# Relational attention: exponentials of the weights made ahead of those of the decays, masking by kind ahead of the selection of scores, copies of the products between

## The chip, the cores and the metric

One core of one Trainium2 chip runs the whole program. The metric is the device time of one execution in microseconds (us); several executions are made and the median is given. Engines are called PE (TensorE), DVE (VectorE), ACT (ScalarE), POOL (GpSimd) and SP (SyncE).

## The reference, cut to what matters

Four graph layers follow one another on 3,125 nodes with 64 features and 100,000 edges sorted by their target. The change touches the third, relational attention, which runs twice with different weights:

```python
def _rgat_conv(x, src, dst, etype, W, Q, K, b):
    xw = jnp.einsum('ni,rio->rno', x, W)
    qn = jnp.einsum('rno,roh->rnh', xw, Q)
    kn = jnp.einsum('rno,roh->rnh', xw, K)
    alpha = jax.nn.leaky_relu(qn[etype, dst] + kn[etype, src], NEG_SLOPE)
    amax = jax.ops.segment_max(alpha, dst, num_segments=n)
    ex = jnp.exp(alpha - amax[dst])
    denom = jax.ops.segment_sum(ex, dst, num_segments=n)
    attn = ex / (denom[dst] + 1e-16)
    out_j = xw[etype, src].reshape(-1, H, hc // H)
    agg = jax.ops.segment_sum(attn[:, :, None] * out_j, dst, num_segments=n)
    return agg.reshape(n, hc) + b
```

There are 8 kinds of edges (relations) and H = 4 heads of 16 features.

## The kernel before, in words

The edges lie 784 to a partition, in order of their target. The softmax and the sum over a target's edges are made as running scans along the edges of a partition, with a running maximum. An edge's step multiplies what has been summed so far by a **decay** (the exponential of the old maximum less the new one, or nothing where a new target starts) and adds the edge's row times its **weight** (the exponential of the score less the maximum).

The 784 edges are worked in 28 halves of 28 edges (`n = BIGB = 28`, half `u = 2b + h`), two halves to a turn of a loop on each engine; the last turn stands behind the loop. For each half:

- **POOL** fetches 23 of the 28 source rows, one indirect DMA for each (`block_rows`, L578), into `gath`, which holds two halves. It starts on half u+2 when ACT has counted `rows_free` for half u.
- The other 5 rows (`ATTN.n`) are made without POOL. DVE writes one-hot tiles (`one_hot`, L1348, 25 for a half, ring of 5), PE picks the sources with them (`pick_sources`, L783, into `psH`), two halves ahead. ACT copies them twice side by side (L1044), PE turns them (`turn_sources`, L794), DVE masks them by kind (`mask_kinds`, L1513, 8 instructions), PE multiplies by the weights of the kinds (`transform_kinds`, L804), ACT copies the products to SBUF (L1061, twice), PE turns them back (`straighten`, L814) and ACT lands them in `gath` (L1067).
- The targets' scores of half u+1 come by a DMA into `qx`, which SP issues right behind the store of half u-1 (L469, L471), when ACT has turned the runs of that half. During half u ACT turns them into PSUM (`turn_scores`, L1078) and spreads the marks of the scan (L1080). DVE scans them (L1359, four pieces), and selects each edge's kind (L1571 to L1580: copy the last column, one-hot of the kind, multiply, reduce). After the multiplication DVE counts `q_free`, and ACT may write the next half's scores over them.
- ACT turns the gathered rows (`turn_rows`, L1088). DVE makes the scores, the running maximum, what the exponentials are to be taken of, and counts `scores_ready`. ACT makes the decays' exponentials, spread over 68 columns (L1093), then the weights' (L1096). DVE multiplies rows by weights (four L1266 on `msgs`, one for each head), scans four times with the decays (L1359 on `rows`), and ACT turns the result for the store (`turn_runs`, L1104).

Every engine works its own list in order. Two lists matter here. ACT's half is: turn the next half's scores, turn this half's rows, exponentials, take the next half's products, next sources, turn the runs. PE picks one-hots 0 to 4 of half u+2, makes the product by kind of half u+1, picks 5 and 6, turns the product back, and picks 7 to 24. Since the ring of one-hots holds five, DVE's one-hot 12 waits until PE has used number 7. PE's number 7 stands behind the turning back.

DVE writes one-hots in between its own work: four with the scans of the target's scores, one after the reduce, five after the mask, two after each of the four multiplications, seven among the last scans.

Of the kernel before, what the change touches and what calls it, by code (L numbers as in the profile page):

```python
# [120 lines left out]
def gnn(nc, t):  # L121
    ctx = ExitStack()
    with ctx:
# [320 lines left out]
        def bc(ap, shape):  # L444
            return ap.to_broadcast(shape)
# [495 lines left out]
        def _(act):  # L941
# [109 lines left out]
                act.sem_inc(gathering, 1)  # L1051
                load_kind(v, u + 1)

            def take_transformed(v, u, h, bias=None):

                for k, out in enumerate(transformed):
                    act.wait_ge(kinds_done, u * 2 + k + 1)
                    some = v.part(k)
                    out = out[0:v.W, 0:some.stop - some.start]
                    if bias is None:  # L1060
                        ins = nc.scalar.activation(across[0:v.W, some], out, ACT.Copy)  # L1061
                    else:
                        ins = nc.scalar.activation(across[0:v.W, some], out, ACT.Identity, bias=bias)
                    ins.then_inc(across_ready, 1)
                act.wait_ge(straightened, u + 1)
                act.wait_ge(msgs_free, u + 1)
                nc.scalar.activation(gath[:, h, BIGB - v.n:, 0:v.W], psO[0][:, 0:v.n * v.W].rearrange(  # L1067
                    "p (j f) -> p j f", j=v.n), ACT.Copy).then_inc(picked_in, 1)
                act.wait_ge(picked_in, u + 1)

            def relational_attention(key):
                a, v, qv, rv = RGAT, ATTN, dst_scores(RGAT.QW), run_rows(RGAT.W, BIGB)

                def turn_scores(b, h):
                    act.wait_ge(spread_in[h], b * 16 + 16)
                    act.wait_ge(q_free, b * 2 + h + 1)
                    act.sem_inc(gathering, 1)
                    nc.scalar.activation(q_by_column[:, :, :, 1:].rearrange("p i c j -> p j i c"),  # L1078
                                         qv[:, h].rearrange("p j (i c) -> p j i c", i=2), ACT.Copy).then_inc(q_turned, 1)
                    nc.scalar.activation(by_column(stay_flat)[:, :, 1:],  # L1080
                                         bc(cont[:, cols(b, h, BIGB)].unsqueeze(1), [P, a.QW, BIGB]),
                                         ACT.Copy).then_inc(q_turned, 1)

                def turn_rows(b, h):
                    act.wait_ge(rows_in[key][h], (b + 1) * 16 * (BIGB - v.n))
                    act.wait_ge(picked_in, b * 2 + h + 1)
                    act.sem_inc(gathering, 1)
                    nc.scalar.activation(gath_turned[:, :, :, :], gath[:, h, :, 0:F].rearrange(  # L1088
                        "p j (k d) -> p k d j", k=a.H), ACT.Copy).then_inc(rows_turned, 1)

                def weights(b, h):
                    act.wait_ge(scores_ready, b * 2 + h + 1)
                    nc.scalar.activation(by_head(decay_flat)[:, :, :, 1:],  # L1093
                                         bc(decay[:, :, :].unsqueeze(2), [P, a.H, a.D1, BIGB]),
                                         ACT.Exp).then_inc(msgs_ready, 1)
                    nc.scalar.activation(by_head(msgs_flat)[:, :, a.D, 1:].rearrange("p k j -> p j k"), expo[:, :, :],  # L1096
                                         ACT.Exp).then_inc(msgs_ready, 1)
                    act.wait_ge(rows_turned, b * 2 + h + 1)
                    act.sem_inc(rows_free, 1)
                    act.sem_inc(msgs_free, 1)  # L1100

                def turn_runs(b, h):
                    act.wait_ge(runs_scanned, b * 2 + h + 1)
                    nc.scalar.activation(rv[:, h, :, 0:a.A].rearrange("p j c -> p c j"), by_column(rows_flat)[:, :, 1:],  # L1104
                                         ACT.Copy).then_inc(runs_turned, 1)
                    act.wait_ge(runs_turned, b * 2 + h + 2)
                    act.sem_inc(block_done[h], 1)

                def half(b, h, hots, more):
                    u = b * 2 + h  # L1110
                    if more:
                        turn_scores(b + h, 1 - h)
                    turn_rows(b, h)
                    weights(b, h)
                    if more:
                        take_transformed(v, u + 1, 1 - h)
                    if hots:
                        next_sources(v, u + 2)
                        take_sources(v, u + 2)
                    turn_runs(b, h)  # L1120

                act.wait_ge(q_first_ready, 1)
                act.sem_inc(runs_turned, 1)
                act.sem_inc(msgs_free, 2)
                first_sources(v, 4)
                next_sources(v, 0)
                take_sources(v, 0)
                turn_scores(0, 0)
                take_transformed(v, 0, 0)
                next_sources(v, 1)  # L1130
                take_sources(v, 1)
                with act.Fori(0, pairs(BIGB) - 1) as b:
                    for h in range(2):
                        half(b, h, True, True)
                half(pairs(BIGB) - 1, 0, False, True)
                half(pairs(BIGB) - 1, 1, False, False)
                act.wait_ge(near_in, 16 * (HALVES + 1))
                act.wait_ge(kind_in, 16 * (HALVES + 1))
                attention_ends(a)
# [120 lines left out]
        def _(dve):  # L1260
# [272 lines left out]
            def relational_attention(key):  # L1533
# [15 lines left out]
                def attend(b, h, hots, more):  # L1549
# [15 lines left out]
                    for c in range(0, a.QW, a.R):  # L1565
# [2 lines left out]
                        q = q_flat[:, i, at:at + a.R * LED]  # L1568
                        st.do(scan(q, stay_flat[:, some], q, 0.0, ALU.mult, ALU.add))
                        one_hots(1)  # L1570
                    st.add(V.tensor_copy(qlast[:, :].rearrange("p (i c) -> p i c", i=2), q_by_column[:, :, :, n]))  # L1571
                    tt(one_of, bc(iota_f[:, 0:REL].unsqueeze(2), [P, REL, n]),
                       bc(extra_now[:, :].unsqueeze(1), [P, REL, n]), ALU.is_equal)
# [4 lines left out]
                    st.wait()  # L1578
                    dve.sem_inc(q_free, 1)
                    st.do(V.tensor_reduce(expo[:, :, :], q_picked.rearrange("p k r j -> p j k r"), AX.X, ALU.add))  # L1580
                    one_hots(1)
                    if more:
                        mask_kinds(v, u + 1)
                    one_hots(RING)

                    dve.wait_ge(landed[h], (b + 1) * 16 * (n - v.n))
# [15 lines left out]
                    st.add(V.tensor_copy(by_column(msgs_flat)[:, :, 0], by_column(rows_flat)[:, :, n]))  # L1602
                    copy(maxrun[:, :, 0:1], maxrun[:, :, n:])

                    dve.wait_ge(msgs_ready, u * 2 + 2)
                    dve.wait_ge(rows_turned, u + 1)
                    dve.sem_inc(gathering, 1)
                    m4 = by_head(msgs_flat)[:, :, :, 1:]
                    for k in range(a.H):
                        tt(m4[:, k, 0:a.D, :], gath_turned[:, k, :, :], bc(m4[:, k, a.D:, :], [P, a.D, n]), ALU.mult)  # L1610
                        one_hots(2)
                    dve.wait_ge(runs_turned, u + 1)
                    dve.sem_inc(gathering, 1)
                    for k in range(a.H):
# [448 lines left out]
```

## Time and profile before

| | |
|---|---|
| Median of 3 runs | 7883.36 us (7879.08 to 7894.72) |
| The profiled execution's own time | 7876.85 us |
| Its span, first to last instruction | 7875.1 us |
| Busy: PE, DVE, ACT, POOL | 5080.5, 6079.5, 2205.9, 5312.0 us |
| Mean granted clock of PE | 0.824 |
| First relational attention, from its first half to its last scan | 4948 to 5861 us |
| Second | 6005 to 6907 us |

The span is the time between the first and the last instruction; 1.75 us of the execution's time lie outside it. A row of the profile that names an engine, a line and a tile is one group of instructions. "Idle before" with an arrow says how long the engine had stood still and who released it.

### The profile page before, as it was taken

How to read it: one execution, taken by the hardware profiler on the slowest of the kernel's cores; microseconds unless marked ns; L12 is line 12 of the kernel's file. 1: busy time of each engine (PE TensorE's matmuls, PEld its weight loads, DVE VectorE, ACT ScalarE, POOL GpSimd, SP SyncE). 2: the span in 40 equal slices, each digit the busy share in tenths (PEclk: the TensorE clock that was granted, in tenths of full speed). 3: DMA queues.
4: the chain of work that ended last, by engine and by line, in shares of the span. 5: the costliest groups of instructions: out<-in, count | busy, mean ns of one | idle time of the engine just before them, and what ended most of it. 6: DMA issues, size and time to landing. Idle time of an engine off the chain costs nothing.

```text
span 7875.1 us, 297693 instructions
## 1 busy us (share of the span) xinstructions
PE 5080.5 (65%) x120793; PEld 4485.9 (57%) x121017; DVE 6079.5 (77%) x17879; ACT 2205.9 (28%) x4874; POOL 5312.0 (67%) x5039
## 2 busy tenths in 40 slices
PE   3766566765677747676477765766636666548874
PEld 3766456764677637676476753545424544436663
DVE  6877678886788868888588876888866888847775
ACT  0100023332233323333133331444432444401110
POOL 4677667773677727777277763777756777647776
PEclk9888788887888878888788887877768777779997
DMA  2233235442455524454144542333323333323332
GB/s 98 72 83 77 71 119 172 173 172 84 142 173 173 172 72 154 172 173 170 56 170 173 173 167 70 80 89 89 89 73 98 91 91 90 91 68 86 93 88 70
DMA packets 302008, 908.83 MB, mean 115 GB/s; under 512 B 115863, under 2 KB 116840, under 8 KB 272280
## 3 DMA queue, kind: packets, MB, share of 16 engines
q1 hardware_dynamic: 92744, 593.45, 20.0%
q0 software_dynamic: 162592, 177.08, 12.0%
q10 hardware_dynamic: 46512, 136.47, 5.2%
q8 instruction: 64, 1.05, 0.1%
q14 instruction: 96, 0.79, 0.0%
HBM read 343.79 MB, written 562.03 MB: 115 GB/s over the span
## 4 chain that ended last, share of the span: by engine, by line
POOL 45%; issue 20%; DVE 18%; PE 11%; DMA 3%; ACT 1%; DVEq 1%; SPq 0%; ACTq 0%; POOLq 0%
POOL msgs L578 30%; POOL gath L578 14%; PE psA L804 4%; DVE rows L1359 3%; DVE msgs L1348 3%; PE psH L783 3%; DVE nodes L1513 2%; PE psA L914 1%; DVE psA L1359 1%; DVE expo L1580 1%; POOL nodes L578 1%; DVE msgs L1266 1%; DVE msgs L1686 1%; DVE qsel L1575 1%; DVE Z L1266 1%
## 5 line engine op out<-in xcount | busy, mean ns | idle before, releaser
L578 POOL DMA_INDIRECT msgs<-pna_table,srci x2240 | 2489.3, 1111 | 1041.2 <-issue 681.1
L769 PE MATMUL psH<-Z,msgs 128*128 128x64 bf16 x44800 | 2229.8, 199 | 898.6 <-DVE msgs L1348 891.6
L769 PEld LDWEIGHTS psH<-Z,msgs 128*128 128x128 bf16 x44800 | 2176.3, 102 | 72.1 <-issue 23.1
L769 PE MATMUL psH<-QN,msgs 128*128 128x64 bf16 x22400 | 2203.1, 199 | 0.0
L769 PEld LDWEIGHTS psH<-QN,msgs 128*128 128x128 bf16 x22400 | 2081.5, 102 | 0.0
L578 POOL DMA_INDIRECT gath<-rgat_table,reli x1288 | 1333.3, 1035 | 479.2 <-issue 377.9
L783 PE MATMUL psH<-Z,msgs 128*128 128x64 bf16 x22400 | 1160.4, 199 | 382.2 <-DVE msgs L1348 380.5
L1348 DVE TENSOR_SCALAR msgs<-gath 128x1024 bf16<-128x1024 bf16 x2800 | 1230.6, 447 | 206.1 <-PE psH L769 186.7
L783 PEld LDWEIGHTS psH<-Z,msgs 128*128 128x128 bf16 x22400 | 1088.5, 102 | 470.3 <-DVE msgs L1348 455.2
L1830 DVE SCALAR_TENSOR_TENSOR rows<-rows,negs_now,psA 128x128 f32<-128x128 f32 x3136 | 1063.1, 339 | 283.4 <-ACT gath L987 220.3
L1834 DVE SCALAR_TENSOR_TENSOR rows<-rows,cont_now,psA 128x128 f32<-128x128 f32 x3136 | 1062.9, 339 | 0.0
L1348 DVE TENSOR_SCALAR msgs<-msgs 128x640 bf16<-128x640 bf16 (+1 forms) x2100 | 735.8, 376 | 276.6 <-PE psH L783 135.8
L578 POOL DMA_INDIRECT gath<-rgcn_table,reli x616 | 603.7, 980 | 257.6 <-issue 187.5
L578 POOL DMA_INDIRECT gath<-gat_table,srci x588 | 585.6, 996 | 264.3 <-issue 178.6
L783 PE MATMUL psH<-Y,msgs 128*128 128x64 bf16 x7000 | 738.4, 200 | 0.3 <-issue 0.3
L783 PEld LDWEIGHTS psH<-Y,msgs 128*128 128x128 bf16 x7000 | 661.0, 103 | 0.0
L1159 ACT ACTIVATE psA<-msgs 128x128 f32<-128x128 f32 (+2 forms) x896 | 321.0, 358 | 822.7 <-DMA msgs<-pna_table,srci 387.6
L764 PEld LDWEIGHTS psH<-qsel 128*128 128x128 bf16 x140 | 14.3, 102 | 885.0 <-ACTq L1187 811.8
L804 PE MATMUL psA<-nodes,wu 128*68 128x128 f32 (+1 forms) x896 | 370.0, 578 | 164.2 <-DVEq L1516 164.2
L1172 ACT ACTIVATE cont_now<-cont 128x14 f32 x224 | 48.1, 215 | 1272.3 <-DVEq L1829 1240.0
L783 PE MATMUL psH<-QN,msgs 128*128 128x64 bf16 x4200 | 397.7, 197 | 0.0
L783 PEld LDWEIGHTS psH<-QN,msgs 128*128 128x128 bf16 x4200 | 381.6, 101 | 0.0
(374 smaller groups left out, 9931.8 us busy)
## 6 DMA issues: line engine op xcount, KB each, us to landing
runs<-rows SPq DMA_DIRECT2D x224, 1792.0 KB
gath<-in_pna_near ACTq DMA_DIRECT2D x116, 512.0 KB
runs<-rows SPq DMA_DIRECT2D x56, 1008.0 KB
msgs<-pna_table,srci POOLq DMA_INDIRECT x2240
runs<-rows SPq DMA_DIRECT2D x28, 924.0 KB
qx<-rgat_spread SPq DMA_DIRECT2D x56, 448.0 KB
runs<-rows SPq DMA_DIRECT2D x28, 896.0 KB
gath<-rgat_table,reli POOLq DMA_INDIRECT x1288
```

The source lines that it names most:

```text
L578: pool.indirect_dma_start(dst, None, table, bass.IndirectOffsetOnAxis(ap=idx, axis=0), **({} if bound is None else dict(bounds_check=bound ...
L769: last = nc.tensor.matmul(psH[:, c * w:(c + 1) * w], hots[s % RING][:, c * P:(c + 1) * P], part[:, s, :], start=False, stop=False)
L783: last = nc.tensor.matmul(psH[:, c * F:(c + 1) * F], v.hots[s % RING][:, c * P:(c + 1) * P], part[:, s, :], start=False, stop=False)
L804: last = nc.tensor.matmul(out[0:v.W, 0:some.stop - some.start], v.weights[:, r, :], v.masked[:, r, some], start=(r == 0), stop=(r == 3))
L914: nc.tensor.matmul(psO[k % 2][:, 0:3 * F], XT[:, k % 2, i * P:(i + 1) * P], wu[:, i, :, :].rearrange("p g n -> p (g n)"), start=(i == 0), ...
L1159: nc.scalar.activation(out[:, :, :, 0:F], rows_, ACT.Copy, scale=-1.0).then_inc(msgs_ready, 1)
L1266: st.do(V.tensor_tensor(out, a, b, op))
L1348: V.tensor_scalar(hots[s % RING], of, float(s), None, ALU.is_equal).then_inc(onehot_ready, 1)
L1359: return V.tensor_tensor_scan(out, data0, data1, initial, op0, op1)
L1513: st.add(V.scalar_tensor_tensor(v.masked[:, r, some], v.kind[:, some], kind_id[:, r:r + 1], psT[k][:, 0:some.stop - some.start], ALU.is_eq ...
L1830: st.add(V.scalar_tensor_tensor(rv[:, h, j, 0:2 * F], before[:, 0:2 * F], negs_now[:, h * n + j:h * n + j + 1], mv[:, 0:2 * F], ALU.add, A ...
L1834: st.add(V.scalar_tensor_tensor(rv[:, h, j, 2 * F:], before[:, 2 * F:], cont_now[:, h * n + j:h * n + j + 1], mv[:, F:], ALU.mult, ALU.add))
```

## The change

In the half of relational attention, on ACT and on DVE:

- ACT makes the weights' exponentials first. The decays' exponentials come after the two copies of the products of the next half, and before these are landed. `take_transformed` is cut in two for that (`take_across`, `land_transformed`); the graph layer after this one calls it whole, as before.
- DVE waits for one count of `msgs_ready` before the multiplications and for the second before the scans. Both were waited for before the multiplications.
- DVE writes the one-hot number 4 and masks the kinds right after the scans of the target's scores, ahead of the copy of the last column and of the selection of the kind. Both stood after the reduce.

```diff
--- before.py
+++ after.py
@@ -1051,7 +1051,7 @@
                 act.sem_inc(gathering, 1)
                 load_kind(v, u + 1)
 
-            def take_transformed(v, u, h, bias=None):
+            def take_across(v, u, bias=None):
 
                 for k, out in enumerate(transformed):
                     act.wait_ge(kinds_done, u * 2 + k + 1)
@@ -1062,11 +1062,19 @@
                     else:
                         ins = nc.scalar.activation(across[0:v.W, some], out, ACT.Identity, bias=bias)
                     ins.then_inc(across_ready, 1)
+
+            def land_transformed(v, u, h):
+
                 act.wait_ge(straightened, u + 1)
                 act.wait_ge(msgs_free, u + 1)
                 nc.scalar.activation(gath[:, h, BIGB - v.n:, 0:v.W], psO[0][:, 0:v.n * v.W].rearrange(
                     "p (j f) -> p j f", j=v.n), ACT.Copy).then_inc(picked_in, 1)
                 act.wait_ge(picked_in, u + 1)
+
+            def take_transformed(v, u, h, bias=None):
+
+                take_across(v, u, bias)
+                land_transformed(v, u, h)
 
             def relational_attention(key):
                 a, v, qv, rv = RGAT, ATTN, dst_scores(RGAT.QW), run_rows(RGAT.W, BIGB)
@@ -1090,14 +1098,16 @@
 
                 def weights(b, h):
                     act.wait_ge(scores_ready, b * 2 + h + 1)
-                    nc.scalar.activation(by_head(decay_flat)[:, :, :, 1:],
-                                         bc(decay[:, :, :].unsqueeze(2), [P, a.H, a.D1, BIGB]),
-                                         ACT.Exp).then_inc(msgs_ready, 1)
                     nc.scalar.activation(by_head(msgs_flat)[:, :, a.D, 1:].rearrange("p k j -> p j k"), expo[:, :, :],
                                          ACT.Exp).then_inc(msgs_ready, 1)
                     act.wait_ge(rows_turned, b * 2 + h + 1)
                     act.sem_inc(rows_free, 1)
                     act.sem_inc(msgs_free, 1)
+
+                def decays():
+                    nc.scalar.activation(by_head(decay_flat)[:, :, :, 1:],
+                                         bc(decay[:, :, :].unsqueeze(2), [P, a.H, a.D1, BIGB]),
+                                         ACT.Exp).then_inc(msgs_ready, 1)
 
                 def turn_runs(b, h):
                     act.wait_ge(runs_scanned, b * 2 + h + 1)
@@ -1113,7 +1123,10 @@
                     turn_rows(b, h)
                     weights(b, h)
                     if more:
-                        take_transformed(v, u + 1, 1 - h)
+                        take_across(v, u + 1)
+                    decays()
+                    if more:
+                        land_transformed(v, u + 1, 1 - h)
                     if hots:
                         next_sources(v, u + 2)
                         take_sources(v, u + 2)
@@ -1568,6 +1581,9 @@
                         q = q_flat[:, i, at:at + a.R * LED]
                         st.do(scan(q, stay_flat[:, some], q, 0.0, ALU.mult, ALU.add))
                         one_hots(1)
+                    one_hots(1)
+                    if more:
+                        mask_kinds(v, u + 1)
                     st.add(V.tensor_copy(qlast[:, :].rearrange("p (i c) -> p i c", i=2), q_by_column[:, :, :, n]))
                     tt(one_of, bc(iota_f[:, 0:REL].unsqueeze(2), [P, REL, n]),
                        bc(extra_now[:, :].unsqueeze(1), [P, REL, n]), ALU.is_equal)
@@ -1578,9 +1594,6 @@
                     st.wait()
                     dve.sem_inc(q_free, 1)
                     st.do(V.tensor_reduce(expo[:, :, :], q_picked.rearrange("p k r j -> p j k r"), AX.X, ALU.add))
-                    one_hots(1)
-                    if more:
-                        mask_kinds(v, u + 1)
                     one_hots(RING)
 
                     dve.wait_ge(landed[h], (b + 1) * 16 * (n - v.n))
@@ -1602,13 +1615,14 @@
                     st.add(V.tensor_copy(by_column(msgs_flat)[:, :, 0], by_column(rows_flat)[:, :, n]))
                     copy(maxrun[:, :, 0:1], maxrun[:, :, n:])
 
-                    dve.wait_ge(msgs_ready, u * 2 + 2)
+                    dve.wait_ge(msgs_ready, u * 2 + 1)
                     dve.wait_ge(rows_turned, u + 1)
                     dve.sem_inc(gathering, 1)
                     m4 = by_head(msgs_flat)[:, :, :, 1:]
                     for k in range(a.H):
                         tt(m4[:, k, 0:a.D, :], gath_turned[:, k, :, :], bc(m4[:, k, a.D:, :], [P, a.D, n]), ALU.mult)
                         one_hots(2)
+                    dve.wait_ge(msgs_ready, u * 2 + 2)
                     dve.wait_ge(runs_turned, u + 1)
                     dve.sem_inc(gathering, 1)
                     for k in range(a.H):
```

What stands there in each engine's list, in the loop of the first relational attention. ACT, first half of a turn, from the turning of the gathered rows (`msgs<-gath`) to the landing of the products (`gath<-psA`); `msgs<-decay` are the decays' exponentials, `msgs<-expo` the weights', `XT<-psA` the copies of the products. Before:

```order
L1088 ACTIVATE msgs<-gath 128x1792 [waits rgat0_rows_in0,picked_in]
L1093 ACTIVATE msgs<-decay 128x68x28 [waits scores_ready]
L1096 ACTIVATE msgs<-expo 128x28x4
L1057 ISA [waits rows_turned]
L1061 ACTIVATE XT<-psA 68x512 [waits kinds_done]
L1061 ACTIVATE XT<-psA 68x128 [waits kinds_done]
L1067 ACTIVATE gath<-psA 128x340 [waits msgs_free,straightened]
```

and changed:

```order
L1096 ACTIVATE msgs<-gath 128x1792 [waits rgat0_rows_in0,picked_in]
L1101 ACTIVATE msgs<-expo 128x28x4 [waits scores_ready]
L1057 ISA [waits rows_turned]
L1061 ACTIVATE XT<-psA 68x512 [waits kinds_done]
L1061 ACTIVATE XT<-psA 68x128 [waits kinds_done]
L1108 ACTIVATE msgs<-decay 128x68x28
L1070 ACTIVATE gath<-psA 128x340 [waits msgs_free,straightened]
```

The decays' exponentials went from ahead of the weights' to behind the second copy of the products, and the wait for the scores is now at the weights'.

DVE, the same half, from the last scan of the target's scores (`psA<-msgs,psA`) to the reduce; `nodes<-rows,kind_id,psA` is the mask, `msgs<-msgs 128x640` a one-hot, `qsel` and `expo` the selection. Before:

```order
L1359 SCALAR_TENSOR_TENSOR psA<-msgs,psA 128x232
L1348 TENSOR_SCALAR msgs<-msgs 128x640 [waits onehot_used]
L1571 COPY qlast<-psA 128x32
L1266 TENSOR_TENSOR onehot<-iota_f,extra_now 128x224
L1575 TENSOR_TENSOR qsel<-psA,onehot 128x448 [waits dve_steps]
L1575 TENSOR_TENSOR qsel<-psA,onehot 128x448
L1580 TENSOR_REDUCE expo<-qsel 128x112 [waits dve_steps]
L1348 TENSOR_SCALAR msgs<-msgs 128x640 [waits onehot_used]
L1513 SCALAR_TENSOR_TENSOR nodes<-rows,kind_id,psA 128x512 [waits kind_ready,turned]
```

and changed:

```order
L1372 SCALAR_TENSOR_TENSOR psA<-msgs,psA 128x232
L1361 TENSOR_SCALAR msgs<-msgs 128x640 [waits onehot_used]
L1361 TENSOR_SCALAR msgs<-msgs 128x640 [waits onehot_used]
L1526 SCALAR_TENSOR_TENSOR nodes<-rows,kind_id,psA 128x512 [waits kind_ready,turned]
...
L1587 COPY qlast<-psA 128x32 [waits dve_steps]
L1279 TENSOR_TENSOR onehot<-iota_f,extra_now 128x224
L1591 TENSOR_TENSOR qsel<-psA,onehot 128x448 [waits dve_steps]
L1591 TENSOR_TENSOR qsel<-psA,onehot 128x448
L1596 TENSOR_REDUCE expo<-qsel 128x112 [waits dve_steps]
```

One one-hot and the mask moved from behind the reduce to ahead of the copy of the last column; `q_free` is counted after the second `qsel` in both.

## Rows read from the trace of the kernel before

**Rows 1.** First attention: window, us, busy PE, PEld, DVE, ACT, POOL, PEclk, DMA, GB/s.

```profile
4948.00:5861.00 913.00, 586.80 (x10580) 433.16 (x10576) 753.87 (x1801) 406.41 (x343) 641.41 (x616) 0.77 0.34 88
```

**Rows 2.** What DVE waited for in the first: total us, times, longest.

```profile
DVE msgs L1266 <- ACT msgs L1096: 62.9, 28, 5.0
DVE msgs L1348 <- PE psH L783: 7.0, 9, 1.2
```

**Rows 3.** The same in the second.

```profile
DVE msgs L1266 <- ACT msgs L1096: 49.0, 27, 5.0
DVE msgs L1348 <- PE psH L783: 7.8, 10, 1.2
```

**Rows 4.** Timeline of DVE, one first half: start, us, what, idle before.

```profile
5212.57 0.18 DVE L1334 COPY cont_now<-cont 128x28 f32 x1 [0.73 <-DVE rows L1359]
...
5217.78 0.17 DVE L1571 COPY qlast<-psA 128x32 f32<-128x32 f32 x1
...
5218.29 1.16 DVE L1575 TENSOR_TENSOR qsel<-psA,onehot 128x448 f32<-128x448 f32 x2
...
5221.73 3.75 DVE L1513 SCALAR_TENSOR_TENSOR nodes<-rows,kind_id,psA 128x512 f32<-128x512 bf16 x8
...
5229.91 0.17 DVE L1275 COPY maxrun<-maxrun 128x4 f32<-128x4 f32 x1
5232.81 0.63 DVE L1266 TENSOR_TENSOR msgs<-msgs 128x448 f32<-128x448 f32 x1 [2.72 <-ACT msgs L1096]
...
5237.78 1.21 DVE L1359 TENSOR_TENSOR_SCAN rows<-msgs 128x493 f32<-128x493 f32 x1
...
5245.52 0.42 DVE L1334 COPY cont_now<-cont 128x28 f32 x1 [0.34 <-DVE rows L1359]
```

**Rows 5.** Timeline of ACT, the same half.

```profile
5224.27 1.28 ACT L1078 ACT_TABLE_LOAD   x1 [6.40 <-DMA qx<-rgat_spread]
...
5227.26 3.45 ACT L1088 ACTIVATE msgs<-gath 128x1792 f32<-128x1792 f32 x1
5230.60 1.79 ACT L1093 ACTIVATE msgs<-decay 128x1904 f32<-128x1904 f32 x1
5232.28 0.39 ACT L1096 ACTIVATE msgs<-expo 128x112 f32<-128x112 f32 x1
5232.47 0.79 ACT L1061 ACTIVATE XT<-psA 68x512 f32<-68x512 f32 x2
```

**Rows 6.** Timelines of ACT and DVE, the second half after it.

```profile
5262.81 1.79 ACT L1093 ACTIVATE msgs<-decay 128x1904 f32<-128x1904 f32 x1
...
5263.16 0.16 DVE L1275 COPY maxrun<-maxrun 128x4 f32<-128x4 f32 x1
```

**Rows 7.** Timeline of PE: the turning of sources, the product by kind.

```profile
5213.08 0.76 PE L794 MATMUL psA<-ident,nodes 128*128 128x128 f32 x5 [1.52 <-ACT nodes L1044]
...
5225.59 6.13 PE L804 MATMUL psA<-nodes,wu 128*68 128x512 f32 x16 [2.74 <-DVEq L1516]
```

**Rows 8.** Chain that ended last: one of its longest products by kind.

```profile
5390.13 7.48 PE psA L804 x16
```

**Rows 9.** A half with a late product: ACT's second-half copy, DVE's one-hots.

```profile
5396.77 0.59 ACT L1061 ACTIVATE XT<-psA 68x512 f32<-68x512 f32 x1 [0.59 <-PE psA L804]
...
5398.08 0.77 DVE L1348 TENSOR_SCALAR msgs<-msgs 128x640 bf16<-128x640 bf16 x2 [1.14 <-PE psH L783]
```

**Rows 10.** Timeline of POOL, gathers of one half and the next.

```profile
5208.91 1.69 POOL L578 DMA_INDIRECT gath<-rgat_table,reli  x1 [0.30 <-issue]
...
5226.86 0.94 POOL L578 DMA_INDIRECT gath<-rgat_table,reli  x1 [0.30 <-issue]
5231.54 0.94 POOL L578 DMA_INDIRECT gath<-rgat_table,reli  x1 [3.73 <-ACTq L1099]
...
5261.38 0.94 POOL L578 DMA_INDIRECT gath<-rgat_table,reli  x1 [0.30 <-issue]
```

**Rows 11.** Line L804: all its matmuls in both, ns least, median, most.

```profile
L804 PE MATMUL psA<-nodes,wu x896: 272/433/1123, 4936.4 to 6869.7; 128*68 128x512 f32 x90, 128*68 128x128 f32 x90
```

## The prediction

> **What bounds the kernel now.** I read the windows first, then what DVE waited for, then the timelines of one turn of the loop, since the change touches only the two relational attentions. In the window of the first [rows 1] DVE is busy 753.87 of 913 us, POOL 641.41, PE 586.80, ACT 406.41: DVE is the fullest, and what it waits for is the first thing to ask. The list of its waits [rows 2] is led by one on ACT: the first multiplication of rows by weights (L1266 on `msgs`) waited 62.9 us over 28 halves for the weights' exponentials (L1096). In the second attention it is 49.0 us [rows 3]. Behind it stands one on PE: one-hots (L1348) waited 7.0 and 7.8 us for matmuls that free the ring.
>
> The timelines say what that wait consists of. I take the half that begins at 5212.57, call that point zero, and give times from there. DVE is through with its scores and copies at 17.5 (5229.91 and 0.17) and starts to multiply at 20.2 [rows 4], after 2.72 us of idle time. ACT [rows 5] had waited 6.40 us for the next half's scores until 11.7, then loaded a table (1.28 us), turned scores and rows, and began the decays' exponentials at 18.0 and the weights' only at 19.7: these end at 20.1, and DVE starts 0.14 later. The decays are not needed until the scans, at 25.2 (5237.78). So the reader is to see a long instruction (1.79 us) whose result has 5 us of time, ahead of a short one (0.39 us) for which DVE stands still. In the second half of the turn [rows 6] ACT is not late: it starts the decays' at 5262.81, 17.3 after that half's zero (5245.52), and DVE is ready at 5263.32, 17.8. Still it must sit out both exponentials.
>
> The second chain is PE's. The mask ends at 12.9 (5221.73 and 3.75) and the product by kind starts at 13.0 [rows 7] and takes 6.13 us, elsewhere 7.48 [rows 8]. With the longer ones it ends after ACT wants it: one copy waited 0.59 us for PE, and the one-hots then 1.14 [rows 9], because PE turns the product back before it uses one-hot 7.
>
> **The change part by part.** *The weights' exponentials first.* From the start of the decays' to that of the weights' is 1.68 us (5230.60 to 5232.28) [rows 5]. Where ACT is late, which is the first half of each turn that has the table load, 13 of 56 halves, the multiplication comes 1.68 us earlier: 13 x 1.68 = 21.8 us. There 1.0 us of DVE's wait stays, since ACT with its table load is what is late next. In the other halves the exponentials would end at 5262.81 + 0.39 = 5263.20, before DVE is ready at 5263.32 [rows 6]. Before, they ended at 5262.81 + 1.68 + 0.39 = 5264.88, and DVE could start at 5265.02; now at about 5263.4. That is 1.6 us, 43 x 1.6 = 68.8 us. Together 90.6 us. As a check, the waits were 111.9 us [rows 2, 3]; what stays is 13 x 1.0, some 0.1 in every other half, and a few us in the half before the last of each attention, whose single wait was 5.0.
>
> *The decays later, behind the copies of the products.* I cost this at nothing. The copies follow the weights' within 0.8 us [rows 5], the decays' take 1.79, so they end near 18.4 + 0.8 + 1.7 = 20.9 where ACT is late. The scans now start at 18.55 + 5.0 = 23.5 (the 5.0 is 5232.81 to 5237.78 [rows 4]). What hides them are the four multiplications and eight one-hots, with 2.6 us to spare; without that cover each half would pay the decays' whole 1.7 us again. The landing in `gath` comes behind the decays as it came behind them before. The count that lets POOL go on is not later either. The second wait on DVE is one more item in front of the scans; I bound it by 0 and 0.06 us, the width of a small step between two neighbours of DVE's list, so 0 to 3 us in 56 halves, and take 0.
>
> *The mask ahead of the selection.* DVE does the same work, so nothing is added; what moves are two releases. One moves up: the mask and its one-hot start behind the last scan of scores, where L1571 stood at 5.2 (5217.78) [rows 4], so the mask runs from about 5.5 to 9.3, not from 9.2 to 12.9. Its inputs are there: PE turned the sources by 5213.84 [rows 7], and ACT copied the kinds ahead of turning the runs, so before its 6.40 us of waiting began at 5.3 [rows 5]. Even a product of 7.48 us [rows 8] then ends at 16.8, ahead of ACT's new first need at 17.3 to 18.0. So the waits on PE should go: 7.0 + 7.8 = 14.8 us [rows 2, 3]. Bounds are 0 and 14.8; I take all, since the product gains 3.6 us and the latest that the waits show is about 1 us late. This also is what makes the first part worth its price: without it the copies, asked for 1.7 us sooner, would wait for PE in most halves, and the decays behind them.
>
> The other release moves down. `q_free` was counted behind the two `qsel` multiplications, at 6.9 (5218.29 and 1.16) [rows 4]. It now stands behind one-hot and mask, 4.2 us more, at 11.1. ACT waits for it before it turns the next half's scores. It used to wait for the DMA until 11.7 [rows 5], so 0.6 us cover the delay, and the DMA hangs on L1104 of the half before, which moves with DVE's own zero. I take 0. Only in the very first half of each attention is there no such DMA to wait for; that half gains about 0.6 us less in the first attention, which I leave in the rounding.
>
> The sum is 90.6 + 14.8 = 105 us. Against the profiled execution, 7876.85, that gives 7772; the median of the runs shown lies 6.5 us above it, so 7778.
>
> **The rivals.** *First, `q_free` becomes the release ACT waits for* (11.1 against 11.7). For it: the margin is a third of what the whole change saves in a half. Against it: both points hang on the same last instructions of DVE's previous half. If it came 0.5 us behind the DMA, 1.1 us later than I place it, the 13 halves in which ACT is late pay 0.5, and the 43 others, where the exponentials end 0.1 to 0.2 before DVE is ready, some 0.3: 6.5 + 13 = 20 us, time 7798; 1 us behind, it is 13 + 34 = 47 us, 7825. I take the nearer as the likelier. Chance 0.09.
>
> *Second, POOL's gathers set the pace.* The 23 gathers of a half run from 5231.54 to 5262.32 [rows 10], 30.8 us, and with the shortest gap of 0.30 a half can't be under 31.1. My first half, with table load, is 32.95 - 1.68 = 31.3; one without is 17.9 to the multiplication and 12.7 from it to the next zero (5232.81 to 5245.52 [rows 4]), 30.6, or 31.0 with the loop's branch (0.73 for 0.34 us of idle time). So half for half POOL could be slower by up to 0.5. Against it: POOL is ahead. The gathers that end at 5227.8 [rows 10] are turned only in the next half, by an L1088 of 3.45 us that ends near 5262.8 [rows 5, 6], so from 5259.3. That is a lead of 31 us, and 0.5 for each of 28 halves takes 14. If it bound all the same, the second attention would lose 14 us: 7792. By the Trainium skill (GPSIMD Engine Reference, 1. Specifications), GpSimd shares its SBUF interfaces with VectorE and the two contend when a DVE instruction has two SBUF inputs; the trace agrees where it shows gathers of 1.69 us beside 0.94 [rows 10], and it would speak for this rival. Chance 0.06.
>
> *Third, slower than before: the copies wait for PE, and the decays behind them.* This needs the product by kind to be long. Its matmuls took between 272 and 1123 ns, median 433 [rows 11], while the granted clock was 0.77 in the mean [rows 1]: both levels, 1.2 and 2.4 GHz, occur within it. Were all eight big ones at 1.12 and the eight small ones at 0.43, it would take 12.4 us and end at 21.7. The turning back and one-hot 7 then end at about 22.8, where DVE wants them at 17.6 + 1.9 = 19.5: 3.3 us in each half, of which 1.9 are the gain, so 1.4 x 56 = 80 us more than before, 7963. It decides from a product of 11.0 us on. Against it: 7.48 is among the longest pieces in the chain, and the pause before it gets shorter, not longer. By the Trainium skill (TensorE: Matmul & The Clock Gate, Part 1), the array's default is the half clock and activity releases it; by that rule a product begun closer to the picks would sooner be at the full level, which speaks against this rival. Chance 0.03.
>
> *Fourth, it does not do what it says*: something else releases the multiplication at 20.2 (it also waits for the turned rows, L1088, but these end at 18.1 [rows 5]). Then nothing moves but the 14.8 us at most; within 0.2%, 7869 to 7883. Chance 0.02.
>
> **How the numbers follow.** The forecast has 0.80. Its own ends: no gain from PE's waits and 3 us for the added wait, 7796; half of the some 24 us of waiting that I leave standing gone as well, 7766. The first rival adds its 20 us to the middle of that, and its dearer form reaches 7825, of which I take half the way beyond 7798: 7812. So the range is 7766 to 7812; it takes in the second and leaves out the last two and the dear end of the first. A measurement of this kernel can tell about 0.2%, 16 us. Faster by more: the forecast, first and second, 0.95; the same: the fourth, 0.02; slower: the third, 0.03.
>
> **What would show it.** In the changed kernel's trace DVE's wait for ACT before the first multiplication should be near 1.0 us in the first halves of the first attention and gone elsewhere, some 24 us in all; one-hots should hardly wait for PE; no wait of the scans for the decays; ACT's first wait in a half should still be for the DMA, not for DVE; POOL's wait for `rows_free`, 3.73 us in the half shown [rows 10], should shrink towards 0.30. Each attention should be some 52 us shorter. I am wrong if ACT's turning of scores waits for DVE, if the copies wait for PE, or if POOL's gathers no longer wait at all and DVE waits for rows.

## The result

The changed kernel took 7782.52 us (median of 4 runs, 7769.57 to 7797.59), the kernel before 7885.72 us (median of 4, 7879.08 to 7894.72). The ratio is 0.9869, with a 95% interval of 0.9848 to 0.9890: 1.3% faster, 103 us. Run again on another chip, it gave 0.9883 (0.9867 to 0.9898), some 92 us.

In the profiled execution, with a time of 7797.59 us and a span of 7795.8 us, the gain lies where the change is. From the zero of the first half to that of the last (the copy to `cont_now`), the first attention takes 838.5 us where it took 885.1, the second 823.7 where it took 874.0: 46.6 and 50.3, together 97 us. The rest of the program, whose code is the same, was 18 us longer in this execution than in the one before; it is the slowest of the four.

Both attentions by the windows (us, PE, PEld, DVE, ACT, POOL, PEclk, DMA share, GB/s), which answer to [rows 1]:

```profile
4964.00:5830.00 866.00, 584.99 (x10570) 439.98 (x10566) 751.51 (x1802) 405.01 (x343) 630.70 (x616) 0.82 0.35 92
5974.00:6825.00 851.00, 583.85 (x10575) 422.60 (x10571) 749.11 (x1803) 388.68 (x330) 633.68 (x617) 0.83 0.36 94
```

DVE is as busy as it was, in 47 us less; the granted clock of PE is 0.82 where it was 0.77. DVE's waits in the first attention, then in the second (total us, times, longest), which answer to [rows 2, 3]:

```profile
DVE msgs L1279 <- ACT msgs L1101: 19.7, 21, 3.4
...
DVE msgs L1361 <- PE psH L783: 3.8, 13, 0.5
DVE msgs L1279 <- DVE maxrun L1288: 1.8, 7, 0.3
```

```profile
DVE msgs L1279 <- DVE maxrun L1288: 6.0, 23, 0.3
DVE msgs L1279 <- ACT msgs L1101: 5.3, 5, 3.3
...
DVE msgs L1361 <- PE psH L783: 2.9, 11, 0.5
```

The wait for the weights' exponentials (now L1101) fell from 111.9 to 25.0 us, that for PE from 14.8 to 6.7. What stands now in many halves ahead of the first multiplication is DVE's own last copy, `maxrun`. ACT in one first half, from 5216.10, which answers to [rows 5]:

```profile
5227.89 1.28 ACT L1086 ACT_TABLE_LOAD   x1 [6.49 <-DMA qx<-rgat_spread]
...
5230.88 3.48 ACT L1096 ACTIVATE msgs<-gath 128x1792 f32<-128x1792 f32 x1
5234.25 0.39 ACT L1101 ACTIVATE msgs<-expo 128x112 f32<-128x112 f32 x1
5234.62 0.76 ACT L1061 ACTIVATE XT<-psA 68x512 f32<-68x512 f32 x2
5235.27 1.79 ACT L1108 ACTIVATE msgs<-decay 128x1904 f32<-128x1904 f32 x1
5236.95 0.45 ACT L1070 ACTIVATE gath<-psA 128x340 f32<-128x340 f32 x1
```

The short exponential goes out 18.15 us after the half's zero and the long one at 19.2, behind the copies. DVE in the same half, which answers to [rows 4]:

```profile
5221.55 3.74 DVE L1526 SCALAR_TENSOR_TENSOR nodes<-rows,kind_id,psA 128x512 f32<-128x512 bf16 x8
5225.45 0.19 DVE L1587 COPY qlast<-psA 128x32 f32<-128x32 f32 x1 [0.15 <-DVE nodes L1526]
...
5225.97 1.16 DVE L1591 TENSOR_TENSOR qsel<-psA,onehot 128x448 f32<-128x448 f32 x2
...
5233.37 0.38 DVE L1288 COPY maxrun<-maxrun 128x4 f32<-128x4 f32 x1
5234.81 0.63 DVE L1279 TENSOR_TENSOR msgs<-msgs 128x448 f32<-128x448 f32 x1 [1.06 <-ACT msgs L1101]
...
5239.71 1.18 DVE L1372 TENSOR_TENSOR_SCAN rows<-msgs 128x493 f32<-128x493 f32 x1
```

The decays are made at 5237.06, the scan wants them at 5239.71: 2.6 us to spare. The mask is over at 9.2, the scores' room is free at 11.0 (5227.13), and ACT is released by the DMA at 11.8. PE by its waits in the first attention:

```profile
PE psA L804 <- DVEq L1529: 70.7, 27, 5.8
PE psA L814 <- ACT XT L1061: 57.6, 27, 4.7
```

The second line was not in the argument ahead of the change. In the kernel before, the same wait was

```profile
PE psA L814 <- ACT XT L1061: 4.2, 5, 1.5
```

So PE now stands still ahead of turning the product back (L814), 57.6 us where it was 4.2. What that does became the subject of the experiments. POOL still waits for `rows_free` in the first attention and no longer in the second:

```profile
POOL gath L578 <- ACTq L1104: 16.9, 13, 1.7
```

### The profile page after: what moved, and what is told of

Same layout as the page of the kernel before. It is cut to its first block, busy times and chain, and to the rows that moved or that the text cites. A ratio compares the mean times of both kernels' runs of the same rounds, so it can differ in the third digit from the quotient of the medians.

```text
span 7795.8 us, 297699 instructions
## 1 busy us (share of the span) xinstructions
PE 5093.1 (65%) x120793; PEld 4499.2 (58%) x121017; DVE 6063.9 (78%) x17879; ACT 2200.0 (28%) x4874; POOL 5316.7 (68%) x5039
## 4 chain that ended last, share of the span: by engine, by line
POOL 45%; issue 21%; DVE 13%; PE 7%; ACT 6%; DMA 6%; ACTq 1%; SPq 0%; DVEq 0%; POOLq 0%
POOL msgs L578 30%; POOL gath L578 14%; DMA qx<-rgat_spread 3%; DVE rows L1372 2%; PE psH L783 2%; ACT rows L1114 2%; ACT msgs L1096 2%; DVE msgs L1361 2%; PE psA L914 1%; POOL nodes L578 1%; DVE msgs L1700 1%; DMA runs<-rows 1%; DVE Z L1279 1%; DVE msgs L1279 1%; DMA rgat_table<-tab 1%
## 5 line engine op out<-in xcount | busy, mean ns | idle before, releaser
L1361 DVE TENSOR_SCALAR msgs<-msgs 128x640 bf16<-128x640 bf16 (+1 forms) x2100 | 714.5, 368 | 253.3 <-PE psH L783 136.8
L804 PE MATMUL psA<-nodes,wu 128*68 128x128 f32 (+1 forms) x896 | 377.8, 588 | 147.9 <-DVEq L1529 147.9
```

The costliest lines, as they stand in the source:

```text
L804: last = nc.tensor.matmul(out[0:v.W, 0:some.stop - some.start], v.weights[:, r, :], v.masked[:, r, some], start=(r == 0), stop=(r == 3))
L1361: V.tensor_scalar(hots[s % RING], of, float(s), None, ALU.is_equal).then_inc(onehot_ready, 1)
```

## The experiments

All are made from the changed kernel, and all ratios are to the kernel before, run on the same chip.

### The two parts apart, and the place of the decays

**Exponentials only**: one-hot 4 and the mask go back behind the reduce.

```diff
-                    one_hots(1)
-                    if more:
-                        mask_kinds(v, u + 1)
                     st.add(V.tensor_copy(qlast[:, :]...
...
                     st.do(V.tensor_reduce(expo[:, :, :], ...
+                    one_hots(1)
+                    if more:
+                        mask_kinds(v, u + 1)
```

> The changed kernel with one-hot 4 and the mask put back behind the reduce; the exponentials keep their new order. My theory, that the two parts need each other: the mask ends at 12.9 us of a half and the product by kind at 19.1 to 20.5, while ACT now asks for it at 17.4 to 18.4, so its copies wait 1 to 3 us for PE, one-hot 12 waits 1 to 2 us behind the turning back, and the decays come 1 to 3 us later but still in time for the scans. Of 1.6 us a half some 0.7 to 0.9 stay: ratio to before 0.994 to 0.996 (7840 to 7855 us). The rival, that the order of the exponentials alone carries the gain: ratio about 0.988 and DVE's waits for PE still near 15 us in both attentions.

Measured: 0.9967 (0.9955 to 0.9979). DVE's wait for ACT is gone as in the changed kernel (20.1 us in both attentions), but its waits for PE are 77.7 us where they were 14.8. The mechanism of the first theory holds, one-hots that wait 1 to 2 us behind the turning back; the loss is larger than it said, since the ratio lies just above its 0.994 to 0.996. One half, ACT, then DVE:

```profile
5237.21 0.39 ACT L1101 ACTIVATE msgs<-expo 128x112 f32<-128x112 f32 x1
5238.48 0.59 ACT L1061 ACTIVATE XT<-psA 68x512 f32<-68x512 f32 x1 [0.88 <-PE psA L804]
```

```profile
5237.77 0.63 DVE L1279 TENSOR_TENSOR msgs<-msgs 128x448 f32<-128x448 f32 x1 [1.07 <-ACT msgs L1101]
5239.79 0.82 DVE L1361 TENSOR_SCALAR msgs<-msgs 128x640 bf16<-128x640 bf16 x2 [1.39 <-PE psH L783]
```

ACT's copy waits for the product, and the one-hot waits for what stands behind the turning back. A wait was exchanged for a shorter one.

**Mask only**: decays, weights, copies, landing, and one wait for both exponentials.

```diff
                     act.wait_ge(scores_ready, b * 2 + h + 1)
+                    decays()
                     nc.scalar.activation(by_head(msgs_flat)[:, :, a.D, 1:]...
...
                         take_across(v, u + 1)
-                    decays()
...
-                    dve.wait_ge(msgs_ready, u * 2 + 1)
+                    dve.wait_ge(msgs_ready, u * 2 + 2)
```

> The changed kernel with the exponentials in the old order (decays, weights, copies, landing, and one wait for both on DVE); one-hot 4 and the mask stay ahead of the selection. My theory: DVE's wait for the weights' exponentials stays at 1.7 to 2.7 us a half, about 112 us in both attentions, and only its waits for PE, 14.8 us, go: ratio 0.998 (7871 us). The rival, that freeing the scores' room 4.2 us later costs something: ratio 1.000 or above, and ACT's turning of scores waits for DVE instead of the DMA.

Measured: 1.0022 (1.0013 to 1.0031), slower. The time was the rival's, but not its reason: ACT's turning of scores waited for the DMA, as before. DVE's waits for PE did not go, they rose from 14.8 to 32.7 us, and those for ACT from 111.9 to 121.5. One half with waits for PE says why. PE, then DVE:

```profile
5298.10 6.14 PE L804 MATMUL psA<-nodes,wu 128*68 128x512 f32 x16 [2.17 <-DVEq L1529]
5309.43 0.80 PE L814 MATMUL psA<-ident,XT 68*128 68x68 f32 x5 [4.32 <-ACT XT L1061]
```

```profile
5311.87 0.33 DVE L1361 TENSOR_SCALAR msgs<-msgs 128x640 bf16<-128x640 bf16 x1 [0.47 <-PE psH L783]
...
5313.47 0.34 DVE L1361 TENSOR_SCALAR msgs<-msgs 128x640 bf16<-128x640 bf16 x1 [0.29 <-PE psH L783]
```

The early product left PE idle for 4.32 us; the turning back then took 0.80 instead of 0.50 us, and the picks fell behind DVE's one-hots. The windows of this kernel (columns as above), for the stretch behind that idle time and for one behind 3.06 us of it, where the turning back took 0.50:

```profile
5309.40:5315.50 6.10, 6.07 (x115) 6.10 (x116) 4.49 (x13) 0.49 (x2) 4.58 (x6) 0.54 0.19 28
...
5177.02:5183.00 5.98, 5.97 (x144) 5.96 (x145) 5.36 (x13) 0.47 (x2) 4.46 (x6) 0.71 0.17 27
```

The granted clock in the first is 0.54, close to the lower level of 1.2 GHz for the whole stretch, in the second 0.71. In both PE is busy without a gap, and does 115 and 144 matmuls. The length of the pause alone does not decide: in the same run the turning back took 0.50 us after a pause of 3.75 us (4976.52) and 0.80 us after one of 3.35 us (5209.41).

**Decays between weights and copies**:

```diff
                     weights(b, h)
+                    decays()
                     if more:
                         take_across(v, u + 1)
-                    decays()
-                    if more:
                         land_transformed(v, u + 1, 1 - h)
```

> The changed kernel with the decays' exponentials right behind the weights', ahead of the copies of the products. My theory, that the place between matters: the copies come 1.7 us later against DVE's multiplications, PE turns the product back 1.7 us later, and one-hot 12 waits 1.0 to 1.5 us for PE in each half: ratio 0.987 + 0.007 to 0.010, so 0.994 to 0.997, with DVE's waits for PE at 50 to 80 us in both attentions instead of 6.7. The rival, that the copies have room: within 0.002 of the changed kernel's 0.987.

Measured: 1.0007 (0.9997 to 1.0016). The whole gain is gone. The direction was mine and the size was not: DVE's waits for PE are 97.0 us, more than the 50 to 80 expected. The waits in the first attention, then in the second:

```profile
DVE msgs L1360 <- PE psH L783: 56.6, 70, 1.9
DVE msgs L1360 <- PE psH L783: 40.4, 55, 1.9
```

Inside the loops PE is idle for up to 4.8 us ahead of the turning back. In the halves in which its clock was low, one-hot 12 waits 1.94 us, and the ones behind it 0.47 and 0.29 more; where the clock was full (1.00 behind 5411.72) it still waits 1.33. So with PE's list as it is, the whole gain hangs on the copies standing ahead of the decays.

**Decays behind the landing**:

> The changed kernel with the decays' exponentials behind the landing of the products too. The landing waits for PE's turning back, so the decays start near 19.9 us of a half and end near 21.7, where the scans want them at 23.1. My theory, that the decays' place is covered by the four multiplications: within 0.002 of the changed kernel's 0.987, and no wait of the scans for them. The rival, that the cover is thinner than I read it: 0.1 to 1 us a half, ratio 0.988 to 0.994, with the first scan waiting for ACT.

Measured: 0.9881 (0.9866 to 0.9896), the same as the changed kernel; the scans waited for ACT once in each attention, 0.9 us, in the half without one-hots between the multiplications. Behind the copies the decays' exponentials have room; what matters is that they do not stand ahead of them.

### The counts and the idle time of PE

The changed kernel itself was run beside the next three:

> The changed kernel itself, once more and on the chip of the three that follow: ratio to before 0.987, which the others are to be held against.

Measured: 0.9883 (0.9867 to 0.9898).

**The scores' room freed later**:

```diff
                     st.wait()
-                    dve.sem_inc(q_free, 1)
                     st.do(V.tensor_reduce(expo[:, :, :], ...
+                    dve.sem_inc(q_free, 1)
```

> The changed kernel with the count that frees the room of the scores behind the reduce instead of ahead of it, 1.9 us later: at 12.95 us of a half, where the DMA of the scores lands at 11.7. My theory, that this count is covered by that DMA in the changed kernel and not beyond it: ACT's turning of scores comes 1.25 us later and waits for DVE; the multiplication comes 1.2 us later in the 13 halves with a table load, 0.95 in 28 and 0.7 in 15, 53 us in all, so the ratio rises by 0.007 to 0.994, a little more if the longer idle time of PE ahead of the turning back slows its clock. The rival, that ACT has more room than that: ratio 0.987 to 0.990.

Measured: 0.9954 (0.9940 to 0.9967), 0.0071 above the changed kernel on the same chip, where 0.007 was expected. ACT's turning of scores now waits for DVE, as the waits of ACT in the second attention show (the 200.4 us are its whole idle time there, most of which the DMA would take as well):

```profile
ACT psA L1086 <- DVEq L1596: 200.4, 26, 10.0
```

In the changed kernel this count stands 4.2 us later than before, and ACT waits for DVE only in the first half of each attention; the next 1.9 us cost 56. The prediction's margin of 0.6 us was real.

**One exponential ahead of the loop**, so that the table is there when the loop begins:

```diff
                 act.wait_ge(q_first_ready, 1)
+                nc.scalar.activation(fw[:, 0, 0:1], tiny[:, 0:1], ACT.Exp)
```

> The changed kernel with one exponential of a single column on ACT ahead of the loop, so that the table is loaded once there and not in each turn of the first attention. My theory: DVE's wait for ACT in the first attention falls from 19.7 to some 6 us, and PE's idle time ahead of the turning back from some 3 to 2 us in these halves, so fewer halves at the lower clock: 13 to 20 us, the ratio falls by 0.002 from 0.987 to 0.985. The rival, that DVE's waits move elsewhere: no change within 0.001.

Measured: 0.9865 (0.9850 to 0.9880), 0.0018 below the changed kernel beside it, where 0.002 was forecast, though the two intervals overlap. The profiles carry it: the first attention takes 823.9 us where in the changed kernel's it took 838.1 and 838.5, DVE's wait for ACT in it is 4.8 us, and the table load is gone from the loop.

**Three more picks ahead of the turning back**:

```diff
-                    pick_sources(v, u + 1, range(v.mask_at, v.mask_at + 2))
+                    turned_at = v.mask_at + (5 if v is ATTN else 2)
+                    pick_sources(v, u + 1, range(v.mask_at, turned_at))
                     straighten(v, u)
-                    pick_sources(v, u + 1, range(v.mask_at + 2, T))
+                    pick_sources(v, u + 1, range(turned_at, T))
```

> The changed kernel with PE picking one-hots 5 to 9 of the half ahead of turning the product back, instead of 5 and 6. PE then has three more to pick (15 matmuls each) in the time in which it stood idle for ACT's copies. Theory after the first four runs, that a product made early leaves PE idle, that its clock then falls and its later picks hold up DVE's one-hots: PE's idle time ahead of the turning back falls from 2 to 3 us to about 1, the granted clock rises, DVE's waits for PE (4.3 and 3.4 us inside the halves) go, and the halves of 31.4 to 31.9 us become 31.0: 5 to 12 us, ratio 0.9855 to 0.9865. The rival, that the clock plays no part in the changed kernel: no change within 0.001.

Measured: 0.9873 (0.9858 to 0.9888), 0.0010 below the changed kernel, within the uncertainty: by the times alone inconclusive. PE's idle time ahead of the turning back fell in the first attention from 57.6 us (51.4 in the changed kernel beside it) to 23.3, and the attention took 833.7 us where it took 838.1 and 838.5. The ratio of 0.9855 to 0.9865 that was expected was not reached.

### The same edit where PE's idle time costs much

On the two kernels that were hurt, it could be told apart. Their expectations count DVE's waits for PE over wider windows than this text, and so have 22, 43 and 104 us for what is called 14.8, 32.7 and 97.0 here.

> The kernel with the mask ahead and the old order of exponentials (ratio 1.0022, slower than before, DVE's waits for PE up from 22 to 43 us), with one-hots 5 to 9 picked ahead of the turning back. Theory, that it was slower because the early product left PE idle for 3.1 to 4.3 us and its clock fell: with three more picks in that time the idle time is 2 to 3 us, the clock holds, DVE's waits for PE fall below 10 us, and the ratio is 0.996 to 0.998, what the mask alone should have given. The rival, that the mask's early place costs DVE or ACT something else: ratio stays at 1.001 to 1.003.

Measured: 0.9985 (0.9976 to 0.9994), where it was 1.0022. The expected 0.996 to 0.998 was missed, but the waits went as said: DVE's waits for PE are 0.2 us, from 32.7. Its waits for ACT stayed at 121.6 us, against 111.9 in the kernel before, so DVE gives back there part of what it gains. The mask ahead alone is worth 0.15%, if PE has something to do after it.

This run also holds PE's order apart from its clock. After a pause of 2.88 us, one of its windows reads

```profile
5086.51:5092.60 6.09, 6.09 (x110) 5.98 (x111) 5.47 (x14) 0.46 (x2) 4.57 (x6) 0.52 0.17 27
```

The clock is as low as in the slow window of the run without the moved picks, and yet DVE does not wait for PE in it. In that run, the window at 0.71 had no such wait either. So by these windows it took both to hold DVE up with the mask alone, the turning back in front of the picks and the low clock; moving the picks was enough to end it.

> The kernel with the decays' exponentials between the weights' and the copies (ratio 1.0007, DVE waits for PE 104 us in both attentions), with one-hots 5 to 9 picked ahead of the turning back. Theory, that its loss is one-hot 12 standing behind the turning back plus a PE clock that fell in the idle time before it: now one-hot 12 needs only pick 7, which is made before, and PE's idle time shrinks from 4.4 to about 3 us: DVE's waits for PE fall below 35 us, ratio 0.988 to 0.991. The rival, that the later copies cost by themselves (late landing, ACT behind): ratio stays above 0.996.

Measured: 0.9869 (0.9854 to 0.9884), where it was 1.0007; DVE's waits for PE are 5.6 us, from 97.0; in the first attention, then in the second:

```profile
DVE msgs L1361 <- PE psH L783: 2.3, 10, 0.3
DVE msgs L1361 <- PE psH L783: 3.3, 12, 0.5
```

It ended even better than the expected 0.988 to 0.991. With the picks moved, the place of the decays no longer matters to what these runs can tell, so the loss before came through PE's turning back in front of the picks, and the later copies cost nothing by themselves.

**Both additions on the changed kernel**:

> The changed kernel with both additions: the exponential of one column ahead of the loop, and one-hots 5 to 9 picked ahead of the turning back. If the two gains are of different halves and add, the ratio is 0.003 below the changed kernel's: 0.9850 to 0.9855 here. If both take away the same idle time of PE, it is that of the first alone, 0.9865.

Measured: 0.9858 (0.9843 to 0.9873), 7748.93 us beside 7860.37 us of the kernel before. It has the lowest ratio of all; its lead over the changed kernel (0.9869 and 0.9883) is 0.1 to 0.25%, from other chips' runs, and over the one with the exponential alone (0.9865) it is not clear of the uncertainty. Whether the two gains add stays open: the ratio lies between the 0.9850 to 0.9855 of the one theory and the 0.9865 of the other. Both attentions now take nearly the same, 825.7 and 824.7 us (823.9 and 827.6 with the exponential alone). DVE's waits for ACT and PE are 8.5 us in the two together; what is left is DVE's own work and its waits for its own results.

## Why the prediction was right, point by point

- **The sum.** Forecast 105 us, 7778; measured 103 us, 7782.5 (ratio 0.9869). The size is right. That the two numbers meet within 2 us is luck: the two attentions, where all of it was to be, are shorter by 97 us in the one profiled execution (46.6 and 50.3, where 52 each was forecast) and by 94 in that of the run on the other chip.
- **The weights' exponentials first: 90.6 us.** DVE's wait for them fell by 86.9 us, and 25.0 stay where about 24 were forecast. In the halves in which DVE was to be last, 1.6 us were to go; some 0.3 of it did not. DVE is ready at 18.0 in the second halves instead of 17.8 and starts 0.26 later, where I had allowed 0.1 [rows 6]. In one of them, which begins at 5309.52, with ACT's exponentials first:

```profile
5326.91 0.39 ACT L1101 ACTIVATE msgs<-expo 128x112 f32<-128x112 f32 x1
5327.08 0.40 DVE L1288 COPY maxrun<-maxrun 128x4 f32<-128x4 f32 x1
5327.74 0.62 DVE L1279 TENSOR_TENSOR msgs<-msgs 128x448 f32<-128x448 f32 x1 [0.26 <-DVE maxrun L1288]
```

ACT is done at 5327.30, so it is not what DVE waits for. The last copy starts at 17.6 in both kernels; from there to the multiplication it is 0.66 us, where the sum had 0.24. In the kernel before, this gap was hidden behind the wait for ACT. It does not come from the wait that the change adds on DVE: that one stands ahead of the scans, and ahead of the multiplication there are the same two waits in both kernels. What the gap consists of is not shown. The added wait, which I bounded by 0.06 us a half and took at 0, shows nothing: the first scan starts 0.08 us before the row of one-hots ahead of it ends (5239.23 and 0.56, against 5239.71), in the kernel before 0.09 (5237.31 and 0.56, against 5237.78).
- **The decays later, at nothing.** Right, with the 2.6 us of room that I gave; moving them further back changed nothing. But I gave no price to the copies' place between, which I named only as part of the order. The run with the decays ahead of them shows that, with PE's list as it was, the gain hung on this place.
- **The mask ahead: 14.8 us.** In the changed kernel DVE's waits for PE fell by 8.1 us, not 14.8. More important, the number was set down as if it added to the other. It does not: order alone 0.9967, mask alone 1.0022, both 0.9869 and 0.9883. The two alone would make 0.999; about 1.1 to 1.2% come from having both (with PE's picks moved the mask alone gives 0.9985, and the two alone would make 0.995). I did say that the mask made the first part worth its price, and the run without it agrees. What I missed is the other half: an early product with late copies leaves PE idle in between. The third rival looked at the pause ahead of the product, which shrank from 2.74 us to 2.17 in the half shown, and not at the one behind it.
- **`q_free` down by 4.2 us, at nothing.** Right: free at 11.0, DMA at 11.8. Its rival's price, some 20 us for 0.5 us too late and 47 for 1, fits the 56 us that the run with the count 1.9 us later cost, some 1.2 us behind the DMA.
- **POOL's gathers.** Their waits for ACT fell from 52.1 to 16.9 us in the first attention and from 49.2 to none in the second, and DVE never waited for rows. The lead of 31 us was enough for 28 halves, as worked out. A faster DVE would need it looked at again.

## What to carry to other kernels

When a result is made ahead of time, ask what its engine does until it is wanted: here the same mask, 3.6 us earlier, was worth 0.15% or cost 0.2% depending on whether PE had picks to do in between. Order an in-order engine's list by who waits for each piece (a short result that another engine stands still for, then what starts a third engine, then what has slack), and try the parts both alone and together, since the gains of two edits in one loop need not add: one wait can take the place of another, or one edit can make room for the other. Work that depends on nobody belongs ahead of the instruction that waits for another engine, not behind it; here this was clear on the two kernels in which PE's picks held DVE up, and not on the changed kernel itself.

## What the runs showed of the hardware

- After 4.3 us without a matmul, PE's next stretch ran at a granted clock of 0.54 and five small transposes took 0.80 us; after 3.06 us, at 0.71, they took 0.50. By the Trainium skill (TensorE: Matmul & The Clock Gate, Part 1), idle PE falls back to half its clock and activity releases it; these rows agree. In the first case PE was busy through the 6.1 us of the row and its clock was still near the lower level on average. The pause alone does not foretell it: after one of 2.88 us the clock was 0.52 over 6.09 us in the run with the mask alone and the picks moved.
- The table load of 1.28 us stood in each turn of the first attention's loop and in none of the second's. One exponential ahead of the loop took it out of all of them. The last exponential ahead of that loop is followed by square roots, and between the two the trace has a load as well (1.28 us at 1001.07). Why the load stands inside the loop is not shown; that an exponential ahead of it takes it out is shown by the edit.
- ACT's wait for the scores' DMA was 6.40 us in the half shown before and 6.49 after; over 26 halves of the first attention 6.41 and 6.51 in the mean. It does not go by how much POOL's gathers pause: with the mask alone they waited 76.0 us for ACT, against 52.1 before, and ACT's wait was 6.47. What the 0.1 us come from is open.
